# Score's rectifier and attention product read one operand from PSUM

## The chip, the cores and the metric

The kernel runs on one NeuronCore of a Trainium2 chip. The metric is the device time of one execution in microseconds (us). Three executions of the kernel before took 3918.78, 3924.8 and 3929.3 us; their median is 3924.8 us. The engines are named as in the profile: PE is TensorE's matmul and PEld its weight load, DVE is VectorE, ACT is ScalarE, POOL is GpSimd, SP is SyncE. A "q" behind a name is an engine's sequencer (SPq, ACTq).

## The reference, cut to what matters

Four graph layers run over 3125 nodes of width 128 and 50000 edges. Only the first, a GATv2 layer, meets the change, and of it the attention scores:

```python
x_l = (x @ W_l).reshape(n, H, C)      # H = 8 heads, C = 16
x_r = (x @ W_r).reshape(n, H, C)
e = (ea @ W_e).reshape(-1, H, C)      # one row for each edge
m = jax.nn.leaky_relu(x_l[src] + x_r[dst] + e, 0.2)
alpha = jnp.einsum('ehc,hc->eh', m, att)
```

For each edge a row of 128 numbers is summed from three parts, rectified (the larger of z and 0.2 z), multiplied by the attention vector and added up over the 16 numbers of each head. Softmax over the edges of a node and the weighted sum follow in later stages.

## The kernel before, in words

The whole kernel is one program in which the stages follow one another, with a barrier between them. The stage of the change is `score_phase`. The edges (with self-loops and padding) make T = 416 tiles of 128 edges, one edge in each partition. Eight tiles (U) are a slot, four tiles (G) a group, so there are 52 slots and 104 groups, a group being 128 partitions by 512 numbers. Buffers exist for four slots (`SLOTS`); the index g counts groups, h the slot's buffer, and b is the first or second group of a slot and also the one of two buffers that the group uses.

The queues work so:

- **SP** loads for each slot the records of its edges (L826) and eight windows of 128 rows of `right` (L830), once the slot four back is scored.
- **DVE** unpacks a slot's records in `extract` (L840 to L858). Its second instruction, L841, makes `loc` and raises `cols[h]`, for which POOL waits.
- **POOL** gathers, for each slot, the rows of `left` at the edges' sources: eight indirect DMAs (L899), each of 128 rows, whose indices lie in SBUF.
- **PE** does two things for a group: `prepare` transposes the attributes and spreads `loc` (L912, L917); `total` sums into the PSUM bank z[b] the attributes' product (L929), the windows by a one-hot matrix (L931) and the gathered rows by the identity (L932). `total` waits for `copied` of the group two back, for the one-hot (`hots`), and, for a slot's first group, for `windows` and `gathered`.
- **ACT** copies z[b] to `lk[:, b]` in SBUF (L960, raising `copied`), and after a slot's second group issues the DMA that stores the slot's gathered rows, 512 KB, to `leftsrc` (L963).
- **DVE** makes a group's one-hot (L865, raising `hots`), and in `score` rectifies (L870, both tensor operands are `lk` in SBUF), multiplies by the attention vector (L872, `lk` and the row ATT of `par`, both in SBUF) and reduces (L874, raising `scored`).

The order on DVE is written out by `ring`: for group g first the one-hot of group g + 1, then `score` of g, and after a slot's first group the `extract` of the slot two further on (`lead`). So POOL may start slot q + 2 only when the first group of slot q is scored and the records of q + 2 are unpacked. On PE the order is `prepare` of g + 1, then `total` of g.

The stages `relation_sum_phase` and `spread_phase` also issue indirect DMAs from POOL (L1776, L2148) beside DVE. Their lines L1698 (adds a PSUM operand, in second place, to a sum in SBUF) and L2082 (first operand in PSUM, second in SBUF) are spoken of below.

Of the kernel before, what the change touches and what calls it, by code (L numbers as in the profile page):

```python
# [17 lines left out]
ALU = mybir.AluOpType  # L18
# [3 lines left out]
P = 128  # L22
D = 128
# [8 lines left out]
LN1_G, LN1_B, LN2_G, LN2_B, ATT, BIAS, L0_B2, L2_B1, L2_B2, L3_B1, L3_B2 = range(11)  # L32
# [5 lines left out]
SLOPE = 0.2  # L38
# [6 lines left out]
G = 4  # L45
# [55 lines left out]
def bc(ap, shape, axis):  # L101

    return ap.unsqueeze(axis).to_broadcast(shape)
# [7 lines left out]
def past(eng, sem, value):  # L111

    if not isinstance(value, int) or value > 0:
        eng.wait_ge(sem, value)  # L114
# [9 lines left out]
def each_ahead(eng, n, body):  # L124

    body(0, False)
    with eng.Fori(1, n - 1) as i:
        body(i, False)
    body(n - 1, True)
# [16 lines left out]
def number(i, h, b=0):  # L146

    return (i * SLOTS + h) * 2 + b
# [7 lines left out]
def ring(i, last, lead=2):  # L156


    for h in range(SLOTS):
        for b in range(2):  # L160
            over = None if last else (i + 1, 0, 0)
            yield ((i, h, b), (i, h, 1) if b == 0 else (i, h + 1, 0) if h + 1 < SLOTS else over,
                   None if b == 1 else (i, h + lead) if h + lead < SLOTS else None if last else (i + 1, h + lead - SLOTS))
# [626 lines left out]
def score_phase(nc, d, k):  # L790
# [5 lines left out]
    with Space(nc, "score") as s:  # L796
# [8 lines left out]
        lk = s.sb("lk", [P, 2, G, D])  # L805
# [3 lines left out]
        z = [s.ps(f"z{b}", [P, G, D]) for b in range(2)]  # L809
# [3 lines left out]
        turned, turned_out = s.sem("turned"), s.sem("turned_out")  # L813
        spread, hots = s.sem("spread"), s.sem("hots")
        summed, copied, leaky, weighed, scored = (s.sem(x) for x in ("summed", "copied", "leaky", "weighed", "scored"))
        block = s.block()
        n = T // (SLOTS * U)

        @block.sync
        def _(sp):  # L820
            def slots_of(i):
                for h in range(SLOTS):
                    q = i * SLOTS + h
                    at = bass.ds(q * U, U)
                    past(sp, scored, reused(i, h))
                    sp.dma_start(rec[:, h], d["records"].rearrange("(t p) w -> p t w", p=P)[:, at, :]  # L826
                                 ).then_inc(loaded[h], 16)
                    nodes = node_registers(nc, mybir.EngineType.SP, k["start_i"][0:1, at])
                    for u in range(U):
                        sp.dma_start(win[:, h, u, :], d["right"][bass.ds(nodes[u], P), :]).then_inc(windows[h], 16)  # L830

            each(sp, n, slots_of)

        @block.vector
        def _(v):
            def extract(i, h):

                at = bass.ds((i * SLOTS + h) * U, U)
                v.wait_ge(loaded[h], (i + 1) * 16)
                v.tensor_copy(ends[:, h, :], rec[:, h, :, DE + SRC])  # L840
                v.tensor_tensor(loc[:, h, :], rec[:, h, :, DE + DST], k["start"][:, at], ALU.subtract).then_inc(cols[h], 1)  # L841
                shape = [P, U, DE]
                v.tensor_tensor(alone[:, h], bc(rec[:, h, :, DE + SELF], shape, 2), bc(k["mean"][:, :], shape, 1), ALU.mult
                                ).then_inc(meaned, 1)
                v.tensor_tensor(k["loc"][:, at], rec[:, h, :, DE + DST], k["start"][:, at], ALU.subtract)
                v.wait_ge(meaned, i * SLOTS + h + 1)
                v.tensor_tensor(ea[:, h], rec[:, h, :, 0:DE], alone[:, h], ALU.add).then_inc(folded, 1)
                v.scalar_tensor_tensor(yf[:, h, :], rec[:, h, :, DE + SRC], float(R), rec[:, h, :, DE + TYPE],
                                       ALU.mult, ALU.add).then_inc(yready, 1)
                v.tensor_copy(k["src"][:, at], rec[:, h, :, DE + SRC])  # L850
                v.tensor_copy(k["w"][:, at], rec[:, h, :, DE + WEIGHT])
                v.tensor_copy(k["dst"][:, at], rec[:, h, :, DE + DST])

                v.scalar_tensor_tensor(selfs[:, h, :], rec[:, h, :, DE + SELF], -2 * P, k["start"][:, at], ALU.mult, ALU.add
                                       ).then_inc(yready, 1)
                v.wait_ge(yready, (i * SLOTS + h + 1) * 2)
                v.tensor_copy(k["relsrc"][:, at], yf[:, h, :])
                v.tensor_tensor(k["away"][:, at], selfs[:, h, :], rec[:, h, :, DE + DST], ALU.subtract)  # L858

            def onehot(i, h, b):  # L860
                g = number(i, h, b)
                v.wait_ge(cols[h], i + 1)
                v.wait_ge(spread, g + 1)
                past(v, summed, g - 1)
                v.tensor_scalar(hot[:, b], rowb[b][:, :, :], k["part"][:, 0:1], None, ALU.is_equal).then_inc(hots, 1)  # L865

            def score(i, h, b):
                g = number(i, h, b)
                v.wait_ge(copied, g + 1)
                v.scalar_tensor_tensor(lk[:, b], lk[:, b], SLOPE, lk[:, b], ALU.mult, ALU.max).then_inc(leaky, 1)  # L870
                v.wait_ge(leaky, g + 1)
                v.tensor_tensor(lk[:, b], lk[:, b], bc(k["par"][:, ATT, :], [P, G, D], 1), ALU.mult).then_inc(weighed, 1)  # L872
                v.wait_ge(weighed, g + 1)
                v.tensor_reduce(k["alpha"][:, bass.ds(g * G, G), :], lk[:, b].rearrange("p g (h c) -> p g h c", h=H),  # L874
                                AX.X, ALU.add).then_inc(scored, 1)

            def body(i, last):
                for group, nxt, later in ring(i, last):
                    if nxt:
                        onehot(*nxt)  # L880
                    score(*group)
                    if later:
                        extract(*later)

            extract(0, 0)
            extract(0, 1)
            onehot(0, 0, 0)
            each_ahead(v, n, body)

        @block.gpsimd  # L890
# [15 lines left out]
        @block.tensor  # L906
        def _(pe):
            def prepare(i, h, b):
                g = number(i, h, b)
                pe.wait_ge(folded, i * SLOTS + h + 1)  # L910
                past(pe, turned_out, g - 1)
                pe.transpose(tp[b][:, 0:G * DE], ea[:, h, b * G:(b + 1) * G, :].rearrange("p g k -> p (g k)"), k["ident"][:, :]  # L912
                             ).then_inc(turned, 1)
                pe.wait_ge(cols[h], i + 1)
                past(pe, hots, g - 1)
                for u in range(G):
                    m = pe.matmul(rowb[b][:, u, :], loc[:, h, b * G + u:b * G + u + 1].to_broadcast([P, P]),  # L917
                                  k["identb"][:, :], start=True, stop=True)
                m.then_inc(spread, 1)

            def total(i, h, b):
                g = number(i, h, b)
                past(pe, copied, g - 1)
                pe.wait_ge(turned_out, g + 1)
                pe.wait_ge(hots, g + 1)
                if b == 0:
                    pe.wait_ge(windows[h], (i + 1) * (16 * U))
                    pe.wait_ge(gathered[h], (i + 1) * (16 * U))
                pe.matmul(z[b][:, :, :], at_sb[:, b, :], k["web"][:, :, :], start=True, stop=False)  # L929
                for u in range(G):  # L930
                    pe.matmul(z[b][:, u, :], hot[:, b, u, :], win[:, h, b * G + u, :], start=False, stop=False)  # L931
                    m = pe.matmul(z[b][:, u, :], k["ident"][:, :], rows[:, h, b * G + u, :], start=False, stop=u == G - 1)  # L932
                m.then_inc(summed, 1)

            def body(i, last):
                for group, nxt, later in ring(i, last):
                    if nxt:
                        prepare(*nxt)
                    total(*group)

            prepare(0, 0, 0)
            each_ahead(pe, n, body)
# [1405 lines left out]
```

## Time and profile before

| | |
|---|---|
| runs, median (lowest to highest) | 3924.8 us (3918.78 to 3929.3) |
| the profiled execution's own time | 3930.56 us |
| its span | 3928.4 us |
| mean granted TensorE clock | 0.783 of full speed |
| busy, share of the span: PE, PEld, DVE, ACT, POOL | 61%, 48%, 61%, 29%, 44% |

The profile describes one execution, whose own time is 5.8 us above the median and which has 2.2 us outside its span. No engine is busy for the whole span: the stages have different limits, so the shares of the page don't tell what the stage of the change is worth, and the trace of that stage has to be read.

### The profile page before, as it was taken

The page shows a single profiled execution, that of the slowest core. Times are in us where ns is not written, and L with a number is a line of the kernel's source. Part 1 is how long each engine was busy: PE and PEld are TensorE (multiplying, and loading weights), DVE is VectorE, ACT ScalarE, POOL GpSimd, SP SyncE. Part 2 cuts the span into 40 slices and gives each one's busy share as a digit, 9 for nine tenths or more (in the row PEclk, how much of TensorE's full clock was granted, in tenths as well). Part 3 has the DMA queues.
Part 4 walks back from the last instruction along what each step waited for, and adds up shares of the span by engine and source line. Part 5 has one row for each costly group of instructions (what it writes and reads, how often), then busy time and mean ns, then how long its engine had stood idle before and what let it go on. Part 6 is the DMA issues. An engine that isn't in the chain of part 4 may idle for free. (4 is left out here: it accounts for less than half of the span.)

```text
span 3928.4 us, 65388 instructions
## 1 busy us (share of the span) xinstructions
PE 2406.7 (61%) x17203; PEld 1871.1 (48%) x17204; DVE 2384.1 (61%) x7752; ACT 1134.5 (29%) x3304; POOL 1714.8 (44%) x1673
## 2 busy tenths in 40 slices
PE   1333332477777616737975666647777677659498
PEld 1333331355555515633445655536666566524345
DVE  8677777666666578645777777865455455531302
ACT  0666664111111114620025555612212120110100
POOL 0677774277777300000037777717777770000000
PEclk9999999688787857868986565666656668879698
DMA  2100000366666205406742222114444437334142
GB/s 84 39 15 15 14 15 11 99 157 157 152 154 158 73 0 144 134 0 244 304 193 54 53 53 54 51 53 146 139 138 143 135 128 193 102 120 181 77 175 101
DMA packets 421285, 417.83 MB, mean 106 GB/s; under 512 B 99568, under 2 KB 387312, under 8 KB 409488
## 3 DMA queue, kind: packets, MB, share of 16 engines
q1 hardware_dynamic: 311072, 267.76, 21.5%
q0 software_dynamic: 53248, 89.99, 8.6%
q10 hardware_dynamic: 56816, 58.40, 4.4%
q8 instruction: 56, 0.92, 0.1%
q14 instruction: 93, 0.76, 0.1%
HBM read 249.99 MB, written 165.97 MB: 106 GB/s over the span
## 5 line engine op out<-in xcount | busy, mean ns | idle before, releaser
L1776 POOL DMA_INDIRECT rel_rows<-relation,rel_idx x416 | 397.2, 955 | 812.2 <-issue 807.4
L2148 POOL DMA_INDIRECT messages<-spread_msg,spread_to x416 | 493.2, 1186 | 211.6 <-issue 118.2
L899 POOL DMA_INDIRECT score_rows<-left,score_ends x416 | 418.4, 1006 | 257.9 <-issue 122.2
L602 POOL DMA_INDIRECT records<-sort_rec,sort_place x416 | 403.4, 970 | 243.6 <-issue 128.4
L1233 PE MATMUL conv_acc<-conv_dense,kept_cuts 128*128 128x512 bf16 (+1 forms) x1500 | 315.2, 372 | 40.0 <-DMA conv_dense<-dense 40.0
L2118 PE MATMUL spread_z<-spread_win,spread_hot 128*128 128x128 f32 x832 | 194.4, 408 | 164.7 <-DVE spread_hot L2077 161.6
L1188 ACT CAST spread_stage<-spread_counts 128x800 bf16<-128x800 f32 x152 | 125.6, 826 | 492.5 <-PE spread_counts L1177 492.5
L1793 PE MATMUL rel_acc<-rel_hot,rel_rows 128*128 128x128 f32 x832 | 185.3, 392 | 127.6 <-ACT rel_hot L1750 104.6
L2118 PEld LDWEIGHTS spread_z<-spread_win,spread_hot 128*128 128x128 f32 x832 | 170.7, 303 | 176.3 <-DVE spread_hot L2077 176.1
L480 PE MATMUL sort_got<-sort_base_hi,sort_oht 128*128 128x25 bf16 x416 | 35.7, 182 | 356.6 <-ACT sort_oht L506 356.6
L929 PE MATMUL score_z<-early_web,score_at_sb 128*128 128x512 f32 x208 | 147.0, 796 | 164.9 <-DMA score_rows<-left,score_ends 116.7
L1233 PEld LDWEIGHTS conv_acc<-conv_dense,kept_cuts 128*128 128x128 bf16 x1500 | 147.8, 99 | 201.1 <-DMA conv_dense<-dense 40.5
L1177 PE MATMUL spread_counts<-spread_both,spread_lo 128*128 128x100 bf16 x1216 | 241.8, 364 | 2.0 <-DVE spread_both L1167 2.0
L1793 PEld LDWEIGHTS rel_acc<-rel_hot,rel_rows 128*128 128x128 f32 x832 | 158.5, 284 | 137.8 <-ACT rel_hot L1750 100.4
L2221 PE MATMUL relation_mm<-relation_wr,relation_ht 128*128 128x512 f32 x500 | 218.7, 595 | 0.0
L1296 DVE TENSOR_TENSOR kept_agg<-kept_agg,conv_win 128x128 f32 x76 | 21.9, 288 | 323.5 <-PE conv_win L1249 316.1
L2244 DVE TENSOR_TENSOR relation_out<-relation_mm,relation_feat 128x512 f32<-128x512 f32 x250 | 170.1, 692 | 71.5 <-PE relation_mm L2221 49.4
L480 PEld LDWEIGHTS sort_got<-sort_base_hi,sort_oht 128*128 128x128 bf16 x416 | 28.1, 104 | 372.3 <-DVE sort_base_lo L444 347.2
L931 PEld LDWEIGHTS score_z<-score_win,score_hot 128*128 128x128 f32 x832 | 171.7, 242 | 69.8 <-issue 69.8
L1177 PEld LDWEIGHTS spread_counts<-spread_both,spread_lo 128*128 128x128 bf16 x1216 | 184.3, 152 | 40.7 <-DVE spread_both L1167 2.8
L960 ACT COPY score_lk<-score_z 128x512 f32<-128x512 f32 x104 | 61.0, 586 | 491.8 <-PE score_z L932 474.7
L931 PE MATMUL score_z<-score_win,score_hot 128*128 128x128 f32 x832 | 196.4, 325 | 0.0
(435 smaller groups left out, 6165.2 us busy)
## 6 DMA issues: line engine op xcount, KB each, us to landing
relation<-relation_out SPq DMA_DIRECT2D x50, 1280.0 KB
conv_dense<-dense SPq DMA_DIRECT2D x18, 3200.0 KB
dense<-spread_stage ACTq DMA_DIRECT2D x19, 1600.0 KB, 5.9
avg_rows<-messages SPq DMA_DIRECT2D x52, 516.0 KB
score_win<-right SPq DMA_DIRECT2D x416, 64.0 KB
leftsrc<-score_rows ACTq DMA_DIRECT2D x52, 512.0 KB, 3.4
gat_rows<-leftsrc SPq DMA_DIRECT2D x52, 512.0 KB
spread_win<-table SPq DMA_DIRECT2D x416, 64.0 KB
```

Source lines behind the costliest of these rows:

```text
L602: pool.indirect_dma_start(out=d["records"][:, :], out_offset=bass.IndirectOffsetOnAxis(ap=place[:, p, u:u + 1], axis=0), in_=rec[:, p, u, ...
L899: pool.indirect_dma_start(out=rows[:, h, u, :], out_offset=None, in_=d["left"][:, :], in_offset=bass.IndirectOffsetOnAxis(ap=ends[:, h, u: ...
L929: pe.matmul(z[b][:, :, :], at_sb[:, b, :], k["web"][:, :, :], start=True, stop=False)
L931: pe.matmul(z[b][:, u, :], hot[:, b, u, :], win[:, h, b * G + u, :], start=False, stop=False)
L1177: m = pe.matmul(self.acc[g % self.banks][:, u - c * PG, 0:Q * NT], self.lo[:, b % 2, :, u], self.both[:, b % 2, :, :, u].rearrange("p h j ...
L1233: m = pe.matmul(acc[i % 2][:, 0:cols].rearrange("p (s c) -> p s c", c=PS * Q), k["cuts"][:, c, h, :], dense[:, i % A, 0:cols // (PS * Q), ...
L1776: pool.indirect_dma_start(out=rows[:, h, u, :], out_offset=None, in_=d["relation"][:, :], in_offset=bass.IndirectOffsetOnAxis(ap=idx[:, h, ...
L1793: m = pe.matmul(acc[b][:, u, :], rows[:, h, b * G + u, 0:D], hot[:, b, u, :], start=True, stop=True)
L2118: m = pe.matmul(z[b][:, u, :], hot[:, b, u, :], win[:, h, b * G + u, :], start=True, stop=True)
L2148: pool.indirect_dma_start(out=d["messages"][:, :], out_offset=bass.IndirectOffsetOnAxis(ap=to[:, h, u:u + 1], axis=0), in_=msg[:, h, u, :] ...
L2221: pe.matmul(mm[g % HK][:, :, :], ht[:, q, :], wr[:, g * GR:(g + 1) * GR, :], start=True, stop=True).then_inc(product, 1)
L2244: v.tensor_tensor(out[:, h, (g % HK) * GR:(g % HK + 1) * GR, :], mm[g % HK][:, :, :], feat[:, g * GR:(g + 1) * GR, :], ALU.add).then_inc(m ...
```

## The change

`score` reads the rectifier's first operand from z[b] in PSUM, where the same numbers lie as in `lk`; the second stays `lk`, and the result still goes to `lk`. The attention vector is copied once into a PSUM bank of its own, and L872 takes it from there as its second operand. The instruction still waits for ACT's copy. As z[b] is now read by DVE too, PE's `total` waits for `leaky` (the rectifier's semaphore) of the group two back instead of `copied`. PSUM held six banks in this stage and holds seven.

```diff
--- before.py
+++ after.py
@@ -813,6 +813,7 @@
         turned, turned_out = s.sem("turned"), s.sem("turned_out")
         spread, hots = s.sem("spread"), s.sem("hots")
         summed, copied, leaky, weighed, scored = (s.sem(x) for x in ("summed", "copied", "leaky", "weighed", "scored"))
+        att, atted = s.ps("att", [P, 512]), s.sem("atted")
         block = s.block()
         n = T // (SLOTS * U)
 
@@ -867,9 +868,9 @@
             def score(i, h, b):
                 g = number(i, h, b)
                 v.wait_ge(copied, g + 1)
-                v.scalar_tensor_tensor(lk[:, b], lk[:, b], SLOPE, lk[:, b], ALU.mult, ALU.max).then_inc(leaky, 1)
+                v.scalar_tensor_tensor(lk[:, b], z[b][:, :, :], SLOPE, lk[:, b], ALU.mult, ALU.max).then_inc(leaky, 1)
                 v.wait_ge(leaky, g + 1)
-                v.tensor_tensor(lk[:, b], lk[:, b], bc(k["par"][:, ATT, :], [P, G, D], 1), ALU.mult).then_inc(weighed, 1)
+                v.tensor_tensor(lk[:, b], lk[:, b], bc(att[:, 0:D], [P, G, D], 1), ALU.mult).then_inc(weighed, 1)
                 v.wait_ge(weighed, g + 1)
                 v.tensor_reduce(k["alpha"][:, bass.ds(g * G, G), :], lk[:, b].rearrange("p g (h c) -> p g h c", h=H),
                                 AX.X, ALU.add).then_inc(scored, 1)
@@ -882,9 +883,11 @@
                     if later:
                         extract(*later)
 
+            v.tensor_copy(att[:, 0:D], k["par"][:, ATT, :]).then_inc(atted, 1)
             extract(0, 0)
             extract(0, 1)
             onehot(0, 0, 0)
+            v.wait_ge(atted, 1)
             each_ahead(v, n, body)
 
         @block.gpsimd
@@ -920,7 +923,7 @@
 
             def total(i, h, b):
                 g = number(i, h, b)
-                past(pe, copied, g - 1)
+                past(pe, leaky, g - 1)
                 pe.wait_ge(turned_out, g + 1)
                 pe.wait_ge(hots, g + 1)
                 if b == 0:
```

## Rows read from the trace of the kernel before

**Rows 1.** Busy time by stretch: span, busy us and (count) per engine, clock, DMA, GB/s.

```profile
749.22:1324.81 575.59, 412.15 (x2352) 333.90 (x2353) 360.32 (x1025) 81.17 (x204) 418.39 (x416) 0.80 0.62 154
```

**Rows 2.** Line L899 alone: durations, and what ended POOL's idle time before it.

```profile
L899 POOL DMA_INDIRECT score_rows<-left,score_ends x416: 942/947/1462, 749.2 to 1323.4; - x139
  issue: 122.2, 376
  DVE score_loc L841: 35.0, 39
```

**Rows 3.** Timeline, POOL, of slots 24 and 25: start, us, engine, line, idle before.

```profile
1014.92 1.04 POOL L899 DMA_INDIRECT score_rows<-left,score_ends  x1 [2.45 <-DVE score_loc L841]
...
1020.09 1.40 POOL L899 DMA_INDIRECT score_rows<-left,score_ends  x1 [0.31 <-issue]
...
1024.30 0.94 POOL L899 DMA_INDIRECT score_rows<-left,score_ends  x1 [0.30 <-issue]
1025.55 1.37 POOL L899 DMA_INDIRECT score_rows<-left,score_ends  x1 [0.31 <-issue]
...
1036.44 0.97 POOL L899 DMA_INDIRECT score_rows<-left,score_ends  x1 [0.54 <-issue]
```

**Rows 4.** Timeline, DVE, beside the gathers of rows 3.

```profile
1019.97 0.69 DVE L870 SCALAR_TENSOR_TENSOR score_lk<-score_lk 128x512 f32<-128x512 f32 x1 [0.76 <-ACT score_lk L960]
...
1025.41 0.69 DVE L872 TENSOR_TENSOR score_lk<-score_lk,kept_par 128x512 f32<-128x512 f32 x1
```

**Rows 5.** Timeline, two other stages: DVE reads PSUM while POOL issues.

```profile
2647.56 0.68 DVE L2082 TENSOR_TENSOR spread_msg<-spread_z,spread_wcol 128x512 f32<-128x512 f32 x1
2647.82 0.96 POOL L2148 DMA_INDIRECT messages<-spread_msg,spread_to  x1 [0.30 <-issue]
...
2037.12 0.28 DVE L1698 TENSOR_TENSOR rel_agg<-rel_agg,rel_acc 128x128 f32 x1
...
2037.23 0.95 POOL L1776 DMA_INDIRECT rel_rows<-relation,rel_idx  x1 [0.30 <-issue]
```

**Rows 6.** Timeline, all engines: end of slot 22 to the release of slot 24.

```profile
1001.29 1.02 POOL L899 DMA_INDIRECT score_rows<-left,score_ends  x1 [0.30 <-DVE score_loc L841]
1001.30 0.38 ACTq L963 DMA_DIRECT2D leftsrc<-score_rows  x1
...
1005.37 2.05 PE L929 MATMUL score_z<-early_web,score_at_sb 128*128 128x512 f32 x2 [3.92 <-DMA score_rows<-left,score_ends]
...
1010.87 0.59 ACT L960 COPY score_lk<-score_z 128x512 f32<-128x512 f32 x1 [8.76 <-PE score_z L932]
...
1011.49 0.76 DVE L870 SCALAR_TENSOR_TENSOR score_lk<-score_lk 128x512 f32<-128x512 f32 x1 [5.12 <-ACT score_lk L960]
...
1013.80 0.16 DVE L841 TENSOR_TENSOR score_loc<-score_rec,kept_start 128x8 bf16<-128x8 f32 x1
```

**Rows 7.** Timeline, all engines: end of slot 24.

```profile
1022.53 0.41 ACTq L963 DMA_DIRECT2D leftsrc<-score_rows  x1
...
1027.49 2.05 PE L929 MATMUL score_z<-early_web,score_at_sb 128*128 128x512 f32 x2 [4.81 <-DMA score_rows<-left,score_ends]
```

**Rows 8.** Groups of DVE instructions by line: mean ns of one.

```profile
L865 DVE TENSOR_SCALAR score_hot<-score_rowb,kept_part 128x512 f32<-128x512 f32 x104 | 77.6, 747 | 2.0
L870 DVE SCALAR_TENSOR_TENSOR score_lk<-score_lk 128x512 f32<-128x512 f32 x104 | 72.2, 694 | 188.2 <-ACT score_lk L960 186.0 <-issue 2.2
L872 DVE TENSOR_TENSOR score_lk<-score_lk,kept_par 128x512 f32<-128x512 f32 x104 | 72.0, 692 | 3.6
```

**Rows 9.** Timeline, DVE, the stage's first record.

```profile
748.12 0.17 DVE L840 CAST score_ends<-score_rec 128x8 int32<-128x8 f32 x1 [3.39 <-DMA score_rec<-records]
```

**Rows 10.** Busy time by stretch (columns as rows 1): TensorE from first matmul to ACT's copy.

```profile
1005.37:1010.87 5.50, 5.50 (x20) 4.40 (x21) 1.00 (x2) 0.00 (x0) 4.28 (x5) 0.50 0.63 145
1016.44:1019.36 2.92, 2.92 (x21) 2.43 (x22) 2.58 (x4) 0.01 (x1) 2.31 (x3) 1.00 0.50 116
```

## The prediction

> **What bounds the kernel now.** I read first the busy time of the changed stage, then POOL's gathers alone, then two slots in order of time, and last the chain from one slot's gathers to the release of the next but one. From POOL's first gather to the end of its last the stage takes 575.6 us; POOL is busy for 418.4 of them with 416 gathers, more than PE with 412 or DVE with 360 [rows 1]. The rest of POOL's time is 122.2 us of gaps, 0.3 us each, and 35.0 us in 39 waits for L841 [rows 2, 3]. So POOL sets the pace nearly alone. Its gather takes 947 ns in the median and 1462 at most [rows 2], while the mean is 418.39 / 416 = 1006 ns [rows 1]: something holds some of them, for 416 x 0.059 = 24.4 us in all.
>
> The timeline says what. The gather at 1020.09 takes 1.40 us and began inside L870, which ran to 1020.66; the one at 1025.55 takes 1.37 and began inside L872, which ran to 1026.10 [rows 3, 4]. Each ends 0.82 or 0.83 us after the DVE instruction. Both DVE lines read two tensors from SBUF. In two other stages a POOL DMA that begins inside a DVE instruction with one of its operands in PSUM takes 0.96 and 0.95 us: in L2082 PSUM is the first operand, in L1698 the second, the two forms that the change makes [rows 5]. So the hold goes with the second SBUF operand. Here the Trainium skill has a statement against the change: SBUF — State Buffer, "Who interferes with whom", tells of a probe in which `tensor_copy` stalled a DMA and `tensor_tensor` didn't; by that L872 would give nothing. The trace disagrees: 1.37 us.
>
> Which slots count? Slots go in pairs. POOL begins an even slot only after a wait: slot 24 at 1014.92 after 2.45 us, slot 26 at 1036.44 after 0.54, against 0.31 ahead of the odd slot 25 [rows 3]. The wait's chain, for slot 24: POOL ends slot 22 at 1002.31; PE begins on it at 1005.37, 3.06 later; ACT copies at 1010.87, 5.50 later; DVE scores from 1011.49 and L841 ends at 1013.96; POOL starts 0.96 after that [rows 6]. That is 12.6 us, longer than the odd slot 23 that POOL issues meanwhile. A pair costs this chain plus the even slot's own 10.3 us of issue. What is saved in an odd slot turns into a longer wait ahead of the even one.
>
> **The change part by part.** *Hold of POOL.* The first gather of an even slot takes 1.04 or 0.97 [rows 3] because of the unpacking, which keeps two SBUF operands; this stays: 26 x up to 0.09 = 2.3 us. The removable hold is 24.4 - 2.3 = 22.1 us, 0.42 us a slot. On the path are the 25 even slots behind the first: 25 x 0.42 = 10.6 us. The 27 others give nothing.
>
> *What is late next.* An earlier POOL end is a gain only if the gathers also land earlier, and there ACT's store of the slot before (512 KB, L963) is in the way. In slot 22 it was issued 1.01 us before POOL's end, and PE started 3.06 after that end [rows 6]; in slot 24 it was issued 2.71 before, and PE started 2.25 after [rows 7]. I read this as the last gather queueing behind the store's packets where the store starts late. Going through the timeline I count 18 of the 25 even slots of the first kind and 7 of the second. In the first kind the landing hangs partly on the store, whose time the change leaves alone; between all lost and nothing lost I take half: 18 x 0.42 / 2 = 3.8. The second kind keeps all: 7 x 0.42 = 2.9. Sum 6.7 us, between 2.9 and 10.6. If POOL's end comes so early that the store starts behind it, that slot gains the difference of the two kinds on top, 3.06 - 2.25 = 0.8; I allow it to two or three slots: 2 us.
>
> *DVE's own durations.* L870 takes 694 ns and L872 692 now [rows 8]. The nearest row with a PSUM operand in this size is L2082, 0.68 us [rows 5]; the dearest that reads PSUM is L865, 747 ns, another operation [rows 8]. Of the chain both lines are part once a pair: between 25 x 2 x (-0.013) = -0.7 and 25 x 2 x 0.054 = +2.7 us. I take -0.6, since L2082 is nearest in operation and shape. Here a rule speaks against the change: the Trainium skill, VectorE: DVE Perf Modes, section on the TRN2 errata, gives a PSUM source 120 cycles of fixed cost and an SBUF source 58, so by an estimate from that page 65 ns more an instruction, 3.2 us over 25 pairs. By that rule the trace of L2082 should read 0.76; it doesn't.
>
> *The wait for `leaky`.* It costs nothing. `total` of group g also waits for `hots` of g, and DVE makes that one-hot after it has wholly scored group g - 2, whose rectifier raised `leaky`. Nothing queued behind on PE sees the new wait; if DVE's order were another, it would cost an L870, 0.69 us a group. The z bank is read by ACT and DVE one after the other, as L870 still waits for ACT's copy.
>
> *The copy of the attention vector* is one small DVE instruction ahead of L840, which waits 3.39 us for the first record [rows 9]: nothing; without that cover, under 0.3 us once. No DMA is added or moved. SP's queue sees `scored` as before.
>
> **The sum:** 6.7 + 2 + 0.6 = 9.3, say 9 us. The profiled execution took 3930.6 us, so it would take 3921.6; that execution lies 5.8 above the median of 3924.8, and the median would be 3916. A measurement of this kernel tells 0.3% from no change, 11.8 us, so the forecast lies just under that.
>
> **The rivals.**
> *The store starts behind the gathers.* The store now comes 1.01 us before POOL's end in slot 22; the change takes some 0.5 us off that, and any delay of the odd slot's sums moves it further. If the order turns over in half of the even slots, 13 x (0.42 + 0.8) + 12 x 0.42 + 0.6 = 21.5 us: 3903. If it does in nearly all, or the gain simply passes whole (10.6 + 0.6: 3914, or 3912 with the removed stalls of DVE such as the 0.76 us at 1011.49 [rows 6]), it lies between 3894 and 3914. For it: the margin is only a few tenths. Against: nothing in the trace of before shows a slot with a store 0.3 to 0.7 before the end. Chance 0.33.
> *All of it is absorbed.* The gathers land when the store allows and the even slots' waits grow by what POOL saves: 0 to 3 us, 3922 to 3925. For it: 18 of 25 slots are of the first kind. It would also be the result if the hold weren't removed by the operand's place, which rows 5 make unlikely. Chance 0.20.
> *Slower: the wait behind the store grows and the clock falls in it.* PE's first group of an even slot takes 5.50 us to ACT's copy where the granted clock is 0.50 (1.2 GHz) and 2.92 where it is 1.00 (2.4 GHz) [rows 10]; ahead of the 5.50 PE had idled 3.92 us [rows 6]. By the timeline nine of the 25 even slots now get through in some 4.5 us, half of the time at the higher level. If POOL's earlier end only brings all the slots into the first kind (7 x 0.8 = 5.6) and the clock down in those nine (9 x 1.0 = 9.0), with the gain absorbed, the kernel is 14.6 - 0.6 = 14 us slower: 3939. It decides where TensorE's added time passes the 7 to 11 us that POOL gives, seven to eleven such slots. Against: POOL's earlier end can't make PE idle longer on the whole. Chance 0.05.
>
> **How the numbers follow.** The forecast (gain 4 to 12 us) has 0.42. The range takes in the turned order at one end and the absorbed gain at the other: 3894 to 3925. Faster by over 0.3%: the first rival and the upper end of the forecast, 0.42. Within: the rest of the forecast and the absorbed case, 0.53. Slower 0.05.
>
> **What would show it.** Right: L899's mean near 952 ns with its maximum near 1.04 us, L870 and L872 at 0.68 to 0.69 us, PE never waiting for L870, and the waits for L841 grown above 35 us because odd slots only hand on their gain. The span from POOL's first gather to its last end near 566 us. The step with the store is right if PE still starts some 3 us after POOL's end in most even slots; if that falls to about 2, the first rival has come. Wrong altogether: gathers of 1.3 to 1.4 us still there, or L870 at 0.75 and more, or time moved in another stage.

## The result and the profile after

The changed kernel takes 3889.58 us (median of six executions, 3884.12 to 3893.9) against 3923.24 for the kernel before (3918.78 to 3929.3): ratio 0.9912, 95% interval 0.9899 to 0.9926. That is 33.7 us faster where 9 were forecast, and 4 us below the range. The profiled execution took 3892.01 us with a span of 3890.2, so the two profiled spans differ by 38.2 us.

I cut the two spans at the same places. Up to the first gather of the score stage they differ by 2.8 us, in the gathers of that stage by 22.9, from there to the next relation stage by 4.8, in the stage that sums by relation by 5.8, and over all the rest by 1.9. So 15.3 of the 38.2 us lie outside the gathers of the stage that the change touches.

The changed stage by stretch, the row that answers to [rows 1] (span, then PE, PEld, DVE, ACT and POOL busy with their counts, granted clock, DMA share, GB/s):

```profile
746.38:1299.08 552.70, 405.11 (x2344) 326.86 (x2345) 358.77 (x1024) 81.18 (x204) 395.51 (x416) 0.81 0.63 160
```

POOL lost the whole removable hold, 418.4 to 395.5 us. The stage lost as much, 575.6 to 552.7. The gathers alone (duration in ns as lowest, median, highest; then POOL's idle time before them by what ended it, in us and times), against [rows 2]:

```profile
L902 POOL DMA_INDIRECT score_rows<-left,score_ends x416: 942/947/1212, 746.4 to 1298.1; - x139
its engine sat idle before it (us, times) until:
  issue: 128.6, 394
  DMA score_win<-right: 99.8, 1
  DVE score_loc L842: 28.6, 21
```

The highest is 1212 ns instead of 1462, and the mean is 395.51 / 416 = 951 ns. The 99.8 us lie ahead of the stage's first gather. The waits for the unpacking fell from 35.0 us in 39 to 28.6 in 21, where the prediction expected them to grow. Each of them holds 0.30 us of issue, so most of that fall is their number: beyond the 0.30, the waits ahead of even slots went from 24.5 to 23.8 us.

DVE's lines, against [rows 8] (busy us and mean ns, then the idle time before them):

```profile
L866 DVE TENSOR_SCALAR score_hot<-score_rowb,kept_part 128x512 f32<-128x512 f32 x104 | 77.6, 747 | 2.6
L871 DVE SCALAR_TENSOR_TENSOR score_lk<-score_z,score_lk 128x512 f32<-128x512 f32 x104 | 71.4, 686 | 165.8 <-ACT score_lk L963 165.8
L873 DVE TENSOR_TENSOR score_lk<-score_lk,score_att 128x512 f32<-128x512 f32 x104 | 71.5, 687 | 3.6
```

686 and 687 ns instead of 694 and 692: the PSUM operand costs these two lines nothing extra. The rule on PSUM sources that the prediction weighed (the Trainium skill, VectorE: DVE Perf Modes, TRN2 errata) is not what these two instructions do.

The timeline from the end of slot 22 to the release of slot 24, against [rows 3, 4, 6] (start, us, engine, line, idle before):

```profile
986.84 0.95 POOL L902 DMA_INDIRECT score_rows<-left,score_ends  x1 [0.30 <-issue]
...
987.50 0.38 ACTq L966 DMA_DIRECT2D leftsrc<-score_rows  x1
...
989.66 0.68 DVE L871 SCALAR_TENSOR_TENSOR score_lk<-score_z,score_lk 128x512 f32<-128x512 f32 x1
989.85 1.75 PE L932 MATMUL score_z<-early_web,score_at_sb 128*128 128x512 f32 x2 [2.19 <-DVE score_hot L866]
990.38 0.69 DVE L873 TENSOR_TENSOR score_lk<-score_lk,score_att 128x512 f32<-128x512 f32 x1
990.76 0.95 POOL L902 DMA_INDIRECT score_rows<-left,score_ends  x1 [0.30 <-issue]
...
994.42 0.59 ACT L963 COPY score_lk<-score_z 128x512 f32<-128x512 f32 x1 [6.11 <-PE score_z L935]
...
997.28 0.16 DVE L842 TENSOR_TENSOR score_loc<-score_rec,kept_start 128x8 bf16<-128x8 f32 x1
...
998.40 1.05 POOL L902 DMA_INDIRECT score_rows<-left,score_ends  x1 [0.44 <-issue]
```

Three things are to be seen. The gather at 990.76 began inside L873 (990.38 to 991.07) and takes 0.95 us; the one that began inside L872 in [rows 3, 4] took 1.37. The store was issued at 987.50, 0.29 us before POOL's end at 987.79, where it had been 1.01 before. And PE starts at 989.85, 2.06 us behind POOL's end instead of 3.06, and no longer waits for the DMA but for the one-hot (L866), so that here the gathers had landed even before that. From POOL's end in slot 22 to POOL's start in slot 24 it is 10.61 us instead of 12.61, though the gathers themselves save only 0.42 us a slot.

To see the whole stage I added up, from the records, every gather's time above 0.945 us and assigned it to the DVE line inside which the gather began, apart for even and odd slots. For the 25 even slots behind the first I took the mean times of two links of the chain: from POOL's end in the slot to PE's first matmul on it, and from there to the start of ACT's copy. One execution of each kernel:

```
                            before  after   rect.  attention  store later
                                            only   only       (before)
stage, gathers (us)         575.6   552.7   575.1  547.6      558.1
held by L870, even / odd    2.7/7.5 0/0     0/0    0.8/2.2    4.3/3.8
held by L872, even / odd    8.1/4.0 0/0     8.1/3.3 0/0       6.3/6.6
held by unpacking           2.5     2.0     2.4    1.2        2.0
PE behind POOL's end        2.73    2.52    2.75   2.45       2.04
  slots over 2.7 us         18      10      17     9          1
PE's first group to copy    5.09    4.88    5.14   4.75       4.90
extra wait ahead of evens   24.5    23.8    35.5   17.1       8.1
```

L870 and L872 are L871 and L873 in the changed kernel. The last three columns are experiments that follow. "Extra wait" is what a gap ahead of an even slot has above the 0.30 us of issue, summed.

### The profile page after: what moved, and what is told of

It reads as the page before. It is cut to its first block and busy times, and to the rows that moved or that the text cites. A ratio compares the mean times of both kernels' runs of the same rounds, so it can differ in the third digit from the quotient of the medians.

```text
span 3890.2 us, 65389 instructions
## 1 busy us (share of the span) xinstructions
PE 2389.3 (61%) x17203; PEld 1859.3 (48%) x17204; DVE 2383.6 (61%) x7753; ACT 1134.3 (29%) x3304; POOL 1689.8 (43%) x1673
## 3 DMA queue, kind: packets, MB, share of 16 engines
q1 hardware_dynamic: 311072, 267.76, 21.7%
## 5 line engine op out<-in xcount | busy, mean ns | idle before, releaser
L602 POOL DMA_INDIRECT records<-sort_rec,sort_place x416 | 403.4, 970 | 241.6 <-issue 126.7
L902 POOL DMA_INDIRECT score_rows<-left,score_ends x416 | 395.5, 951 | 256.9 <-issue 128.6
L1299 DVE TENSOR_TENSOR kept_agg<-kept_agg,conv_win 128x128 f32 x76 | 21.9, 288 | 322.8 <-PE conv_win L1252 315.1
```

Of the source, the lines that this page charges most:

```text
L602: pool.indirect_dma_start(out=d["records"][:, :], out_offset=bass.IndirectOffsetOnAxis(ap=place[:, p, u:u + 1], axis=0), in_=rec[:, p, u, ...
L902: pool.indirect_dma_start(out=rows[:, h, u, :], out_offset=None, in_=d["left"][:, :], in_offset=bass.IndirectOffsetOnAxis(ap=ends[:, h, u: ...
```

## The experiments

They ran on three chips, each ratio against the kernel before on the same chip: the first four on one where it took 3925.89 us, the next four on one where it took 3951.48, the last three on one where it took 3927.76.

**The rectifier's operand alone**, with PE's wait for `leaky`:

```diff
-  v.scalar_tensor_tensor(lk[:, b], lk[:, b], SLOPE, lk[:, b], ALU.mult, ALU.max)
+  v.scalar_tensor_tensor(lk[:, b], z[b][:, :, :], SLOPE, lk[:, b], ALU.mult, ALU.max)
-                past(pe, copied, g - 1)
+                past(pe, leaky, g - 1)
```

> Only L870 takes its first operand from PSUM (with the wait for leaky); L872 keeps two SBUF operands. Theory A (a gather of POOL is held by a DVE instruction with two SBUF operands; what it saves passes on where the gathers land ahead of ACT's store): the gather's mean falls from 1006 ns to 975 to 990, since only the gathers that begin inside L872 are still held, up to 1.46 us; the kernel is 8 to 20 us faster than before. Rival B (it is not the hold but something that comes with the change as a whole, such as the later wait or the phase of the stage): no relation to the number of held gathers, and the gain is either all 34 us or none.

Measured: 0.9996 (0.9987 to 1.0005), 3923.85 us. The gather's mean is as expected, but the 8 to 20 us didn't come. The gathers:

```profile
L899 POOL DMA_INDIRECT score_rows<-left,score_ends x416 | 406.9, 978 | 268.4 <-issue 117.8 <-DMA score_win<-right 100.2 <-DVE score_loc L841 50.4
```

POOL got 11.5 us shorter and its waits for L841 15.4 longer (50.4 against 35.0). By the table the rectifier had held POOL 7.5 us in odd slots and 2.7 in even ones, and the extra wait ahead of even slots grew by 11.0. This is the prediction's statement on odd slots seen by itself: what is saved there turns into a wait. The even slots' part was lost too in this execution: over 25 pairs their issue is 3.2 us shorter, but PE starts later by 0.6 us in all and its first groups take 2.4 us more.

**The attention product's operand alone**, with the bank, the copy and its wait:

```diff
-  v.tensor_tensor(lk[:, b], lk[:, b], bc(k["par"][:, ATT, :], [P, G, D], 1), ALU.mult)
+  v.tensor_tensor(lk[:, b], lk[:, b], bc(att[:, 0:D], [P, G, D], 1), ALU.mult)
+            v.tensor_copy(att[:, 0:D], k["par"][:, ATT, :]).then_inc(atted, 1)
```

> Only L872 takes its second operand from PSUM (the attention vector in a bank of its own); L870 and the wait for copied stay as before. Theory A: the gather's mean falls to 975 to 990 ns, gathers that begin inside L870 are still held, and the kernel is 8 to 20 us faster. Were the second place of the operand not enough to free POOL, the mean would stay at 1006 ns and the time within 3 us of before. Rival B as for the rectifier alone.

Measured: 0.9924 (0.991 to 0.9938), 3892.76 us, within the interval of the whole change, and so more than the 8 to 20 us expected. The gather's mean fell further than expected too, to 954 ns: the rectifier still has two SBUF operands, but only 24 gathers began inside it, where 50 did before, and its hold fell from 10.2 to 3.0 us.

```profile
L902 POOL DMA_INDIRECT score_rows<-left,score_ends x416 | 397.0, 954 | 251.0 <-issue 131.7 <-DMA score_win<-right 100.4 <-DVE score_loc L842 18.9
```

Its stage is 5.1 us shorter than that of the whole change in the profiled executions, while its median is 3.2 us longer; the profiled execution (3884.95 us) is the fastest of its six and lies 7.8 us under their median, so the two stages can't be compared to better than that. What holds of both is that the attention product carries nearly the whole gain of the stage. The ratio also holds what the copy of the vector does elsewhere, which is measured below. The attention product's hold fell in even slots (8.1 of 12.1 us), the rectifier's in odd ones (7.5 of 10.2).

**PE's later wait alone:**

```diff
-                past(pe, copied, g - 1)
+                past(pe, leaky, g - 1)
```

> Only PE's wait: leaky of the group two back in place of copied; all operands as before. Theory A and the prediction: no change, within 4 us, gather mean 1006 ns, PE never waiting for L870, since the one-hot of a group is made behind the rectifier two back. Rival B (the later wait spreads PE's and ACT's use of the banks and makes the gain): some of the 34 us shows here.

Measured: 1.0005 (0.9994 to 1.0015), 3925.62 us. Giving the bank back later costs nothing that can be told.

**The store later, on the kernel before.** The store of slot q is issued behind ACT's copy of the first group of slot q + 1, so behind the landing of its gathers:

```diff
+            def store(i, h):
+                act.wait_ge(gathered[h], (i + 1) * (16 * U))
...
+                              rows[:, h]).then_inc(stored[h], 16)
...
-                    if b == 1:
-                        act.wait_ge(gathered[h], (i + 1) * (16 * U))
...
+                    if b == 0 and h > 0:
+                        store(i, h - 1)
...
+                    elif b == 0 and i > 0:
+                        store(i - 1, SLOTS - 1)
...
+            store(n - 1, SLOTS - 1)
```

> The kernel before, with ACT's store of a slot's gathered rows issued one group later, behind the copy of the next slot's first group. The operands stay in SBUF, so POOL is held as before: gather mean 1000 to 1010 ns. If the store ahead of the last gather delays its landing (step of the prediction), PE now starts 1.8 to 2.3 us after POOL's end in the even slots in place of 3.0, and the kernel is 12 to 22 us faster than before with no hold removed. If the store plays no part, PE's start stays some 3 us behind POOL's end and the time within 4 us of before.

Measured: 0.9961 (0.9949 to 0.9973), 3907.85 us.

```profile
746.20:1304.30 558.10, 404.52 (x2356) 327.14 (x2356) 360.60 (x1025) 81.51 (x206) 415.83 (x416) 0.81 0.63 158
```

The stage is 17.5 us shorter with POOL as busy as before (415.8). PE now starts 2.04 us behind POOL's end on average instead of 2.73, and over 2.7 us in one of the 25 even slots instead of 18; 25 x 0.69 = 17.3. (PE's first groups give 3.5 us more, and POOL starts 4.8 us later behind the unpacking, since in some pairs the odd slot now takes longer than the chain: in five the gap ahead of the even slot is the bare 0.30 us.) So a store that is issued some 1 us ahead of POOL's end delays the landing of the gathers, by 17 us over the stage. The prediction read this from two slots; here it is shown over the stage.

**The store later, on the changed kernel.** The same edit on top of the change:

> The changed kernel with ACT's store of a slot issued one group later, as in the earlier run on the kernel before. Theory A: the ten even slots whose gathers still land behind the store (PE 2.9 to 3.2 us after POOL's end) come to 1.8 to 2.3 us, POOL's waits fall from 24 us to 5 to 14, and the kernel is 8 to 18 us faster than the changed one, 42 to 52 us faster than before. If the store's order was no cause, it stays within 4 us of the changed kernel.

Measured: 0.9899 (0.9882 to 0.9917), against 0.9912 for the change alone: 5 us on this chip, inside the intervals. The expectation was missed.

```profile
773.70:1322.90 549.20, 402.70 (x2356) 322.48 (x2356) 359.15 (x1025) 81.31 (x205) 394.13 (x416) 0.81 0.64 161
```

The slots with a start over 2.7 us fell from ten to two, but the mean only from 2.52 to 2.39 us, and 25 x 0.13 = 3.3 is what the stage gave (3.5). Where the store went explains that. Take for each even slot the store that was issued last ahead of PE's start, and how long ahead of POOL's end it was. The four traces, with the store in either place, fall into one picture:

```
store issued before POOL's end   PE starts behind that end   seen in
0.8 to 1.6 us                    2.8 to 3.2 us, 18 slots     before
0.49 to 0.62                     2.9 to 3.2, 9 slots         after
0.42 to 0.48                     3.0, 2.1, 2.4               after
0.19 to 0.38                     1.9 to 2.3, 6 slots         after
1.9 to 2.7                       1.9 to 2.6, 7 and 6 slots   before, after
2.6                              2.7, 1 slot                 later store, before
3.6                              2.0, 1 slot                 after
3.2 to 3.6                       2.4 to 2.9, 18 slots        this one
4.65 to 7.0                      1.7 to 2.2, 7 slots         this one
3.2 to 3.4                       2.4 to 2.6, 4 slots         later store, before
3.9 to 4.6                       1.7 to 2.3, 10 slots        later store, before
none within 5                    1.7 to 2.0, 10 slots        later store, before
```

On the changed kernel the later store isn't clear of the gathers. In 18 of the 25 even slots it comes 3.2 to 3.6 us ahead of POOL's end, with a start near 2.6 us, where the change alone already had 15 of its slots at 1.9 to 2.6. I had expected it to be clear of the gathers everywhere, as it is in 20 slots of the kernel before.

The first rows of the table hold over all the traces of this study. With the store 0.49 to 1.6 us ahead of POOL's end, PE starts 2.8 to 3.4 us behind it, in all of 123 such slots in ten traces, and always waits for the gathers. With 0.19 to 0.38 us it starts 1.9 to 2.4 us behind, in all of 27 slots in four traces; in 22 of these the profile names DVE's one-hot as what PE waited for last, so the gathers landed earlier still. Between 0.38 and 0.49 us both occur, in 14 slots. The row of 1.9 to 2.7 us is wider in other traces, with starts of up to 2.8 us. Stores issued behind POOL's end occur in three traces, and there PE mostly waits for the one-hot, so they don't tell when the gathers landed.

**A slot more of lead, on both kernels.** POOL may run three slots ahead instead of two, so that it no longer waits for the chain:

```diff
-                for group, nxt, later in ring(i, last):
+                for group, nxt, later in ring(i, last, 3):
...
             extract(0, 1)
+            extract(0, 2)
```

> The kernel before with DVE unpacking a slot's records three slots ahead instead of two, so that POOL is released a slot earlier. All operands in SBUF. Theory A: POOL's waits for L841 (24.5 us beyond the gap) go nearly to nothing, POOL's pace is 416 gathers at 1006 ns and 0.30 us of gap, the score stage takes 545 to 552 us and the kernel is 23 to 31 us faster than before. If PE or DVE set the pace next, the gathers are waited for elsewhere and the gain is under 15 us.

> The changed kernel with the same unpacking three slots ahead. Theory A: with no wait left, every removed hold counts, in odd slots too: against the kernel before with three slots ahead the score stage should be shorter by the whole hold, 20 to 25 us, at 524 to 530 us, and the kernel 23 to 27 us faster than changed kernel, some 57 to 62 us faster than before. If another engine takes over below 550 us, the difference between the two kernels with three slots ahead is less than half of the hold.

Measured: on the kernel before 0.9907 (0.989 to 0.9924), 3920.12 us; on the changed one 0.9831 (0.9816 to 0.9846), 3886.82 us, the fastest version of the study. The stage on the kernel before, with three slots of lead:

```profile
775.60:1323.20 547.60, 401.49 (x2356) 329.93 (x2356) 363.06 (x1028) 81.98 (x206) 421.13 (x416) 0.82 0.67 162
```

and on the changed kernel:

```profile
767.30:1289.30 522.00, 397.33 (x2356) 324.25 (x2356) 360.71 (x1026) 81.95 (x206) 395.53 (x416) 0.83 0.69 169
```

The extra waits ahead of even slots are 0.0 us in both. Now the stage differs by exactly what POOL's busy time does: 547.6 - 522.0 = 25.6 and 421.1 - 395.5 = 25.6. With POOL alone setting the pace every hold counts, the odd slots' too. In the kernel of the change only the even half does. The gain against the kernel before is somewhat above what was expected (57 to 62 us): 64.7 by the medians.

**The copy without its use.** The bank, the copy and its wait stand, and the product still reads `par`:

```diff
+        att, atted = s.ps("att", [P, 512]), s.sem("atted")
...
+            v.tensor_copy(att[:, 0:D], k["par"][:, ATT, :]).then_inc(atted, 1)
...
+            v.wait_ge(atted, 1)
```

> The kernel before with the bank, the copy of the attention vector and its wait added, but nothing reads the copy: both operands of L872 stay in SBUF. Theory A (the operand's place makes the gain of the score stage): score stage 575 us from POOL's first gather to its last end, gather mean 1006 ns, no gain there. A second question is open: the relation sum, a stage whose code is unchanged, ran in 529.5 us in both kernels that have the added instructions and in 535.5 to 537.9 in the four that don't. If the two added DVE instructions do that by themselves, the relation sum takes about 530 us here and the whole is some 6 to 8 us faster than before; if it comes from the operand in PSUM or from the earlier end of the score stage, it stays at 536 and the whole within 3 us. Rival B (the added instructions, not the operand, make the gain in score too): 550 us there and 30 us in all.

Measured: 0.9965 (0.9952 to 0.9978), 3941.56 us, so 9.9 us under the kernel before by the medians. Yet its gathers take 577.3 us, with POOL busy as before:

```profile
770.80:1348.10 577.30, 407.30 (x2351) 329.68 (x2352) 359.96 (x1025) 81.09 (x204) 415.41 (x416) 0.80 0.63 153
```

So an edit of which nothing is used makes the kernel faster, and not in the score stage. One place is the stage that sums by relation, which is 529.6 us long here and in the changed kernel 529.9, against 535.7 before. The line at which a turn of its loop begins on DVE, in the kernel before (busy us and mean ns, then the idle time before it):

```profile
L422 DVE TENSOR_TENSOR rel_ohh<-rel_all_hi,kept_iotab 128x100 bf16<-128x100 bf16 (+1 forms) x104 | 27.7, 267 | 69.5 <-issue 61.8
```

and in the changed kernel:

```profile
L422 DVE TENSOR_TENSOR rel_ohh<-rel_all_hi,kept_iotab 128x100 bf16<-128x100 bf16 (+1 forms) x104 | 27.4, 264 | 17.5 <-issue 10.4
```

51 us of idle time with no releaser went away. One of the stalls in the timeline of the kernel before:

```profile
2235.58 0.16 DVE L454 TENSOR_TENSOR kept_place<-rel_inside,rel_outside 128x4 f32 x1 [0.22 <-DVE rel_outside L451]
2241.27 0.26 DVE L422 TENSOR_TENSOR rel_ohh<-rel_all_hi,kept_iotab 128x100 bf16<-128x100 bf16 x1 [5.53 <-issue]
```

There are ten such stalls of 5.2 to 6.0 us, one in a turn of the loop. Most of their time is hidden, since POOL paces that stage at 40.1 us a turn in either kernel, and from its first gather to its last it takes 524.5 us before and 524.1 after. But DVE's ten turns with a stall take 41.6 us on average where the changed kernel's take 40.2, so DVE falls behind POOL, and what is left of that shows at the end: from POOL's last gather to the stage's end it is 9.9 to 11.0 us with stalls and 4.4 to 5.3 without.

**One and two instructions of no use, on the kernel before.** To take the bank, the PSUM write and the wait out of it, DVE clears one element, or two, that are written again before anyone reads them:

```diff
+            v.memset(yf[:, 3, 0:1], 0.0)
+            v.memset(yf[:, 2, 0:1], 0.0)
```

> The kernel before with two DVE memsets of one element each, into a tile that is overwritten later, where the change puts its copy; no new bank, no operand moved. Theory C (the two added DVE instructions shift the code of the relation sum's loop, and ten stalls of 5.2 to 6.0 us ahead of L422, one at each turn of DVE's loop, go with that): no such stall, the stage ends some 5 us after POOL's last gather instead of 10, relation sum about 530 us, the whole 5 to 12 us faster than before; score stage 575 us, unchanged. Rival D (the stalls go because of the seventh PSUM bank or the semaphore): ten stalls and 536 us remain, the whole within 4 us of before.

> As with two memsets, but one. Theory C says only that the number of instructions ahead decides: the stalls are either all there (536 us) or all gone (530 us), never half, and the rest of the kernel is as before.

Measured: 0.9971 (0.9961 to 0.9982), 3918.38 us, with two; 0.9979 (0.9967 to 0.9991), 3918.74 us, with the first alone. Against 3927.76 that is 9.4 and 9.0 us by the medians. The gathers take 577.0 and 575.4 us, as before; the relation sums 531.0 and 529.7. L422 with one cleared element:

```profile
L422 DVE TENSOR_TENSOR rel_ohh<-rel_all_hi,kept_iotab 128x100 bf16<-128x100 bf16 (+1 forms) x104 | 27.5, 264 | 18.0 <-issue 10.5
```

The stalls are gone with one 1-element instruction ahead of the score stage's loop, over 1300 us before the first of them. What the added instruction does plays no part, nor does a seventh PSUM bank. Nor is it the time at which the later stage begins: with one cleared element it begins at 2018.6 us, without stalls, and with three slots of lead on the kernel before at 2018.2, with them. What the versions without stalls have in common is that DVE's later code is shifted by a few instructions; that this is the cause is argued, as no run looked at the code's place.

**Four more such instructions, on the changed kernel**, to see whether a further shift changes anything (four `memset` lines like those above, on `yf` and `selfs`):

> The changed kernel with four more one-element memsets on DVE beside its copy. Theory C: the loop's code moves again; if it comes back to a bad place, stalls of 5 us ahead of L422 return and the relation sum takes 536 us, otherwise 530; the score stage keeps its gain (548 to 553 us). Were the gain of the score stage itself one of code place, it would change by more than 10 us here.

Measured: 0.9915 (0.9901 to 0.993), 3893.13 us, as the change alone; the relation sums take 529.5 us. The versions with neither copy nor cleared elements (the rectifier's operand, PE's wait, the later store and the third slot of lead, each on the kernel before) all have the stalls, at 535.5 to 537.9 us. The one with three slots of lead has more DVE code ahead as well and keeps them, so more code alone doesn't remove them; its place matters, or its amount.

**A second place outside the score stage.** The profiles show another part of the gain, in the node layer between the score stage and the next relation stage, which does the same work in all versions. The whole of it in the kernel before, and in the changed kernel (columns as above: span, then PE, PEld, DVE, ACT and POOL busy, granted clock, DMA share, GB/s):

```profile
1645.50:1776.49 130.99, 52.70 (x250) 46.52 (x250) 59.63 (x199) 38.59 (x52) 0.00 (x0) 0.59 0.00 0
```

```profile
1619.62:1745.99 126.37, 48.11 (x250) 42.25 (x250) 59.64 (x199) 38.56 (x52) 0.00 (x0) 0.65 0.00 0
```

PE does the same matmuls in 4.6 us less, at a mean granted clock of 0.65 instead of 0.59, and the stage is 4.6 us shorter. Over the thirteen traces it takes 131 us in the kernel before, with the later wait alone and with one cleared element, and 126 to 128 us in the ten others, with and without the copy. So this part isn't the copy's doing; it goes with the clock that PE is granted there, and what sets that wasn't looked at.

## Why the prediction was wrong, point by point

*What bounds the stage* was right. The hold goes with the second SBUF operand, in whichever place: mean 1006 to 951 ns where 952 was expected. The Trainium skill, SBUF — State Buffer, "Who interferes with whom", says that a DVE instruction with at most one SBUF input, outside the 2-port perf modes, doesn't contend with GpSimd; the trace after agrees (0.95 us inside L873). The probe told of in the same section, in which `tensor_tensor` stalled no DMA, doesn't describe these gathers. The hold that is left is that of the unpacking, 2.5 us before and 2.0 after.

*Hold of POOL* was right in size, with some luck. Even slots held 8.1 + 2.7 = 10.8 us, and 10.6 were worked out by spreading 22.1 us evenly over the slots. By line it isn't even: the rectifier's is mostly in odd slots, so its edit alone gives nothing, and the attention product's mostly in even ones.

*What is late next* is the first step that failed. It took half of the gain in 18 even slots as lost behind the store (3.8 instead of 7.6 us), and allowed 2 us for two or three slots in which the order turns over. Nothing was lost, and eight slots came clear of the delay: those with a start over 2.7 us fell from 18 to 10, and PE's mean start behind POOL's end from 2.73 to 2.52, 25 x 0.21 = 5.3 us. The prediction took the store as a fixed obstacle, while POOL's end moves towards it in every slot. The prediction noted the margin itself, in its rival "The store starts behind the gathers", and held against that rival that no slot with a store 0.3 to 0.7 us before the end was seen. Those are the slots that the change made, and in the six with 0.38 us or less PE starts 1.9 to 2.3 us behind POOL's end. The store is issued behind POOL's end in none of the 25 slots (0.19 us ahead at the least): it needn't, to be out of the way.

A term was missing next to it: PE's first group of an even slot takes 4.88 us instead of 5.09, 25 x 0.21 = 5.3 us. The traces show that this is the granted clock. One group of the changed kernel, from PE's first matmul to ACT's copy, against [rows 10]:

```profile
989.85:994.42 4.57, 4.57 (x21) 3.61 (x22) 2.52 (x4) 0.00 (x1) 3.44 (x4) 0.63 0.62 138
```

In these two traces the groups under 4.8 us have a mean granted clock of 0.60 to 0.68 (a fifth to a third of their time at the higher level, not half as the prediction had it), and all others 0.50 to 0.58; there were nine of the first kind before, and there are 15 after. In eight slots of the changed kernel PE idled only 2.2 to 2.7 us ahead of the group, which no slot did before (3.5 at the least), and all eight are of the faster kind. Idle time alone doesn't decide it, since with the later store groups behind 2.8 to 3.1 us of idle time took either some 4.6 or 5.5 us, so what raised the clock in more slots is argued and not shown.

*The sum of the stage*: 10.8 + 5.3 + 5.3, and 25 x 13 ns = 0.3 for DVE's durations, is 21.7 us of the 22.9 measured. Taken as whole links over the 25 chains from slot 0 to slot 48 nothing is left open: the even slots' issue fell from 260.4 to 249.0 us, POOL's end to PE's start from 68.2 to 62.9, PE's first groups from 126.7 to 121.0, and the last pair from 21.9 to 21.3; that is 23.0, and no other link changed by more than 0.2. The first rival's 21.5 us is near this by luck in part: it had 13 slots gain 0.8 us each, where eight came clear, and the first groups, which it didn't count, made up the rest.

*The copy of the attention vector* is the second step that failed: "nothing; under 0.3 us once". The instruction costs nothing itself, but with it ten stalls in another stage ended, as they did with one cleared element in its place. In the changed kernel that is 5.8 us in the relation sums. The one- and two-element experiments gave 9.0 and 9.4 us of the total by the medians, of which the profiles place 6.0 and 4.7 in the relation sums; with two elements the rest is in the node layer (131.0 to 126.4 us), with one it wasn't found. By the profiles the 33.7 us are 22.9 in the score stage, 5.8 in the relation sums and 4.6 in the node layer, of which the prediction had counted the first alone. It had written "time moved in another stage" as a sign that it was wrong altogether, and it did move. Without the stalls' end the result would have been 3895 to 3899, inside the range.

*The wait for `leaky`* cost nothing, as worked out, and was measured alone at 1.0005. *DVE's own durations* were right (0.6 us forecast, 0.3 by the chain). *The odd slots give nothing* was right, shown by the rectifier alone, but the sign named for it was wrong: the waits for L841 were to grow above 35 us and fell to 28.6 (24.5 to 23.8 beyond the issue), because the chain behind the even slots shortened by 11.0 us in all, about as much as the odd slots did.

*The range* was too narrow at its fast end, since it held no case with a gain outside the stage. The slower rival has no support: PE's first groups were granted more clock, not less, and no version is slower than the kernel before by anything clear of the noise.

Two things stay open. Why one more instruction of DVE ends the stalls at L422 isn't known: the trace calls them issue, with nothing that released them, and no run looked at how the code is fetched. And the 4.8 us between the score stage's last gather and the next relation stage (451.7 to 446.9) lie within the scatter of that stretch, which is 446.1 to 454.2 over all the runs. Of them 4.6 are the node layer's, where the lower clock is seen in the traces, but not why three versions of thirteen get it.

## What to carry to other kernels

When an engine that another one holds gets free, look at every transfer that is issued within some 3 us of its end and not only at its own shorter time: here it decided about 1 us in a slot whether a store was issued 0.5 or 0.3 us before POOL's end, and the hold was 0.42. Don't pass a gain on to the next link in part without a row that shows the loss. Ask in which slot of a pair a hold falls, too; with one more slot of lead every hold counts, and that lead was worth as much as the change, and the two together twice as much (0.9907, 0.9912 and 0.9831). And before crediting an edit with some 0.3%, time a version that adds the same instructions and uses none of them, and cut both spans at the stages' borders.

## What the runs showed of the hardware that was not expected

A DMA of 512 KB issued by ACT delays the landing of the indirect DMAs that POOL issues about the same time: by some 1 us (PE starts 2.8 to 3.4 us behind POOL's end instead of 1.9 to 2.4) if it is issued 0.49 to 1.6 us before POOL's end, and by nothing that PE waits for if it is issued 0.19 to 0.38 us before. Issuing it later made the stage 17.5 us shorter in the kernel before.

An indirect DMA of POOL that begins inside a DVE instruction of 128x512 with two SBUF operands takes up to 1.46 us instead of 0.947; with one operand in PSUM, in first or second place, it takes 0.95.

One added DVE instruction of one element in one stage went with the end of ten stalls of 5.2 to 6.0 us each at the turn of a DVE loop in a later stage, and with 9.0 us less for the kernel (9.4 with two such instructions); some 6 us of it lie in that stage.
